# Reading the input by 32 gathers and writing the result by 32 scatters from GpSimd, in place of plain transfers from the sync queue

## The chip, the cores and the metric

One core of one Trainium2 chip runs the whole program. The metric is the device time of one execution in microseconds (us); the time shown for the kernel before is the median of three runs. The engines are PE (matrix multiplication), DVE (vector), ACT (scalar), POOL (GpSimd) and SP (sync, which issues transfers only); a letter q behind a name (SPq) means that engine's instruction queue.

## What is computed

The reference is a decoder of two layers over a float32 input `x` of 32 batches, 128 steps and 128 channels. Six sublayers are added to the input one after the other:

```python
x = x + _L0_attn_ref(_layernorm(x), ...)            # time mixing over the steps, channel mixing
x = x + _L0_xattn_ref(_layernorm(x), ctx, ctx, ...) # attention to 77 context tokens
x = x + _L0_ffn_ref(_layernorm(x), ...)             # eight experts, two chosen per step
x = x + _L1_attn_ref(_layernorm(x), ...)            # state space scan, feed-forward
x = x + _L1_xattn_ref(_layernorm(x), ctx, ctx, ...)
x = x + _L1_ffn_ref(_layernorm(x), ...)             # gated feed-forward in quantised numbers
return x
```

The change touches how `x` comes in and how the last sum goes out, and none of the arithmetic.

## The kernel before, in words

The running sum `x` stays in on-chip memory for the whole program, as `x_res`: 128 partitions, one for each step, and on each partition 32 batches of 128 channels. So one row of 512 bytes in main memory (one batch, one step) is one row of 128 channels on one partition.

The program is a sequence of blocks. Within a block each engine has its own list of instructions, ordered by semaphores; between blocks all engines meet in a barrier. In the trace a block's barrier appears under the line that opens the block: a DRAIN on each engine's queue, which ends when the engine's earlier work is done, and then EVENT_SEMAPHORE steps.

The loading block (`load_block`, L376 on) has three parts. SP issues two transfers for `x` (L381), each of 16 batches, which count 16 on the semaphores `x_loaded[0]` and `x_loaded[1]` when they have landed. ACT issues three transfers for weights and constants (L385 to L387). POOL fills `ones` and one column of `hT` (L391, L392).

The next block, `time_mix_block` (from L460), begins with POOL's five small fills (L463 to L467), with ACT's table load (L575) and its preparation of weights (L577 to L594), and with the statistics of the first layer norm on DVE (`Norm.vector_stats`, L182). There DVE takes one statistic per batch, 32 in all, in the order of the batches; ahead of batch 0 and batch 16 it waits for the half of `x` that holds them. After the 32nd come some small steps on 32 columns (L187 on), two turns by ACT for the seed of an inverse root (L228, L230), the scaling of the first batches (L236), and PE's first transposes (L288).

The last block is `quantised_ffn_block`. Its last stage goes over eight chunks of four batches each (`NIT` is 4 turns of two chunks). For each chunk ACT rounds (L1995), DVE converts 128x1536 numbers (L1922), PE multiplies (L2036), and DVE adds the product to four batches of `x_res` (L1928) and raises `dx`. SP waits for this (`sp.wait_ge(dx.sem, ...)`) and issues one store of those four batches to the output (L2047), and after the eighth it waits for all stores to have landed:

```python
sp.wait_ge(dx.sem, dx.done(it, f"add{p}"))
at = bass.ds((it * 2 + p) * CH, CH)
sp.dma_start(dst[:, at, :], mem.x[:, at, :]).then_inc(stored, 16)
```

POOL has one small fill at the beginning of this block (L1857) and nothing else in it.

Of the kernel before, what the change touches and what calls it, by code (L numbers as in the profile page):

```python
# [13 lines left out]
B, T, C = 32, 128, 128  # L14
S = 77
CH = 4
NCH = B // CH
W = CH * T
NIT = NCH // 2
# [31 lines left out]
class Steps:  # L51
# [5 lines left out]
    def __init__(self, sem, names, ahead=0, base=0):  # L57
        self.sem, self.names, self.ahead, self.base = sem, names.split(), ahead, base
        assert len(set(self.names)) == len(self.names)
# [13 lines left out]
class Memory:  # L73


    def __init__(self, nc, ctx):
        def sb(name, shape, dt=F32):
            return ctx.enter_context(nc.sbuf_tensor(name, shape, dt))

        self.x = sb("x_res", [128, B, C])  # L80
        self.xl = sb("x_norm", [128, B, C])
        self.hT = sb("hT", [128, B, T + 1])
        self.pack = sb("pack", [128, NPACK])
        self.rows = sb("rows", [1, len(ROWS) * C])
        self.b_proj = sb("b_proj", [128, C])
        self.ones = sb("ones", [128, 128])
        self.bn = sb("bn", [128, B, 6])
        self.stats_taken = False
        self.tmp = sb("bn_sums", [128, 5, B])
        self.mean = sb("mean", [128, B])  # L90
        self.rs = sb("rs", [128, 5, B])
        self.ps = ctx.enter_context(nc.psum_tensor("psum", [128, 8 * W], F32))

        self.norm_sems = [ctx.enter_context(nc.semaphore(f"norm_{n}")) for n in ("stats", "seeds")]
        self.norm_counts = [0, 0]
        self.nc = nc
        self.hn = None
        self.attention_sems = {}
# [43 lines left out]
class Norm:  # L142
# [28 lines left out]
    def vector_stats(self, dve):  # L171
        m, d, g, N = self.mem, self.stats, self.seeds, B // 2
        stat, tmp, rs = m.bn, m.tmp, m.rs

        def after(name):
            dve.wait_ge(d.sem, d.done(0, name))

        if not self.taken:
            for n in range(B):
                if self.loaded and n % N == 0:  # L180
                    dve.wait_ge(self.loaded[n // N], 16)
                last = dve.bn_stats(stat[:, n, :], self.src[:, n, :])  # L182
            last.then_inc(d.sem, 1)
            after("bn")


        dve.tensor_tensor(tmp[:, 0, :], stat[:, :, 1], stat[:, :, 4], ALU.subtract).then_inc(d.sem, 1)  # L187
        dve.tensor_tensor(tmp[:, 2, :], stat[:, :, 2], stat[:, :, 5], ALU.add)
        dve.tensor_tensor(tmp[:, 3, :], stat[:, :, 1], stat[:, :, 4], ALU.add).then_inc(d.sem, 1)
        after("diff")  # L190
        dve.scalar_tensor_tensor(tmp[:, 1, :], tmp[:, 0, :], 32.0, tmp[:, 0, :], ALU.mult, ALU.mult).then_inc(d.sem, 1)
        after("sums")
        dve.tensor_scalar(m.mean[:, :], tmp[:, 3, :], 0.5, None, ALU.mult).then_inc(d.sem, 1)
        after("square")
        dve.tensor_tensor(tmp[:, 4, :], tmp[:, 1, :], tmp[:, 2, :], ALU.add).then_inc(d.sem, 1)
        after("var")
        dve.tensor_scalar(rs[:, 0, :], tmp[:, 4, :], 1.0 / C, EPS, ALU.mult, ALU.add).then_inc(d.sem, 1)
        dve.tensor_scalar(rs[:, 3, :], tmp[:, 4, :], 1.0 / C, None, ALU.mult).then_inc(d.sem, 1)

        def newton(out, veps, seeded, y, half, root):  # L200

            dve.wait_ge(g.sem, g.done(0, seeded))
            dve.tensor_tensor(tmp[:, 0, :], out, out, ALU.mult).then_inc(d.sem, 1)
            after(y)
            dve.scalar_tensor_tensor(tmp[:, 1, :], tmp[:, 0, :], -0.5, veps, ALU.mult, ALU.mult).then_inc(d.sem, 1)
            after(half)
            dve.scalar_tensor_tensor(out, tmp[:, 1, :], 1.5, out, ALU.add, ALU.mult).then_inc(d.sem, 1)
            after(root)

        newton(rs[:, 1, :], rs[:, 0, :], "seed", "y", "half", "root")  # L210
        if self.double:
            dve.tensor_tensor(tmp[:, 2, :], rs[:, 3, :], rs[:, 1, :], ALU.mult).then_inc(d.sem, 1)
            after("inner")
            dve.tensor_tensor(tmp[:, 3, :], tmp[:, 2, :], rs[:, 1, :], ALU.mult).then_inc(d.sem, 1)
            after("variance")
            dve.tensor_scalar(rs[:, 4, :], tmp[:, 3, :], EPS, None, ALU.add).then_inc(d.sem, 1)
            newton(rs[:, 2, :], rs[:, 4, :], "seed2", "y2", "half2", "root2")
            dve.tensor_tensor(rs[:, 2, :], rs[:, 2, :], rs[:, 1, :], ALU.mult).then_inc(d.sem, 1)
            dve.scalar_tensor_tensor(rs[:, 3, :], m.mean[:, :], -1.0, rs[:, 1, :], ALU.mult, ALU.mult).then_inc(d.sem, 1)
            after("both")  # L220
# [148 lines left out]
def load_block(nc, mem, ctx, x, pack, rows, b_proj):  # L369


    def sem(n):
        return ctx.enter_context(nc.semaphore(n))

    x_loaded, loaded = [sem("x_loaded0"), sem("x_loaded1")], sem("loaded")
    with nc.Block() as block:  # L376
        @block.sync
        def _(sp):
            for h in range(2):
                at = slice(h * B // 2, (h + 1) * B // 2)  # L380
                sp.dma_start(mem.x[:, at, :], x[at].rearrange("b t c -> t b c")).then_inc(x_loaded[h], 16)  # L381

        @block.scalar
        def _(act):
            act.dma_start(mem.pack[:, :], pack).then_inc(loaded, 16)  # L385
            act.dma_start(mem.rows[:, :], rows).then_inc(loaded, 16)
            act.dma_start(mem.b_proj[:, :], b_proj).then_inc(loaded, 16)  # L387

        @block.gpsimd
        def _(pool):  # L390
            pool.memset(mem.ones[:, :], 1.0)  # L391
            pool.memset(mem.hT[:, :, 0:1], 0.0)  # L392
    return x_loaded, loaded
# [1362 lines left out]
def quantised_ffn_block(nc, mem, ctx, out):  # L1756


    def sem(n):
        return ctx.enter_context(nc.semaphore(f"q_{n}"))  # L1760
# [13 lines left out]
    n = Norm(nc, mem, ctx, "qn", mem.x, whole=True)  # L1774
# [16 lines left out]
    dx = Steps(sem("down_add"), "add0 add1", 1)  # L1791
    de = Steps(sem("down_pe"), "out0 out1", 1)
    magic_set = sem("magic")
    stored = sem("stored")
# [59 lines left out]
    with nc.Block() as block:  # L1854
        @block.gpsimd
        def _(pool):
            pool.memset(consts[:, 0:1], MAGIC).then_inc(magic_set, 1)  # L1857
# [179 lines left out]
                                             wT[:, 2, k * C:(k + 1) * C], start=(k == 0), stop=(k == 2))  # L2037
                    last.then_inc(de.sem, 1)

        @block.sync  # L2040
        def _(sp):
            dst = out.rearrange("b t c -> t b c")
            with sp.Fori(0, NIT) as it:
                for p in range(2):
                    sp.wait_ge(dx.sem, dx.done(it, f"add{p}"))
                    at = bass.ds((it * 2 + p) * CH, CH)
                    sp.dma_start(dst[:, at, :], mem.x[:, at, :]).then_inc(stored, 16)  # L2047
            sp.wait_ge(stored, 16 * NCH)


def build(nc, x, ctx_tokens, pack, rows, b_proj, w_fc, w_proj, v_mask, out):
    with ExitStack() as ctx:
        mem = Memory(nc, ctx)
        x_loaded, loaded = load_block(nc, mem, ctx, x, pack, rows, b_proj)
        with mem.block_memory("time_mix", ARENA):
            time_mix_block(nc, mem, ctx, x_loaded, loaded)
        with mem.kept_memory():
            with nc.sbuf_tensor("scores_split0", [128, SCORE_WORDS], F32R) as split, \
                    mem.block_memory("attention0", ARENA - KEPT_WORDS - SCORE_WORDS):
                attention_block(nc, mem, ctx, 0, v_mask, ctx_tokens, split)  # L2060
            experts_block(nc, mem, ctx, w_fc, w_proj)
            with mem.block_memory("state_space", ARENA - KEPT_WORDS):
                state_space_block(nc, mem, ctx)
            with nc.sbuf_tensor("scores_split1", [128, SCORE_WORDS], F32R) as split, \
                    mem.block_memory("attention1", ARENA - KEPT_WORDS - SCORE_WORDS):
                attention_block(nc, mem, ctx, 1, v_mask, ctx_tokens, split)
        with mem.block_memory("ffn", ARENA):
            quantised_ffn_block(nc, mem, ctx, out)
# [63 lines left out]
```

## Time and profile before

| what | value |
|---|---|
| median of three runs | 1458.87 us (1458.21 to 1461.39) |
| the profiled execution | 1455.28 us |
| its span, first to last instruction | 1453.3 us |
| mean granted TensorE clock | 0.871 |
| moved by DMA over the span | 23.88 MB, mean 16 GB/s |

The profile is of one execution. Its span is 2.0 us shorter than that execution's own device time, and that execution is 3.6 us below the median of the runs. Times in the rows are microseconds from the start of the span unless they are marked ns. A DMA-issuing instruction is shown on the queue of the engine that issues it and does not count as that engine's busy time; how long its data took to land is told apart from it. Idle time of an engine is put down to what released it, as far as semaphore events tell.

### The profile page before, as it was taken

What the parts mean: (1) busy time and instruction counts of PE and PEld (TensorE: products, weight loads), DVE (VectorE), ACT (ScalarE), POOL (GpSimd) and SP (SyncE); (2) the same over time, 40 slices, a digit from 0 to 9 for tenths busy, and PEclk for the clock granted to TensorE, in tenths of its full rate; (3) what the DMA queues carried; (4) which work ended last, traced back from release to release, by engine and by line L of the source; (5) the groups of instructions that cost most, each with busy time, mean ns of one, the idle gap of its engine ahead of it and who ended that gap; (6) DMA issues with size and microseconds to landing.
All of it is one profiled execution on the core that took longest, in us unless ns stands there. A gap on an engine that the chain in (4) does not pass through costs nothing. (4 is left out here: it accounts for less than half of the span.)

```text
span 1453.3 us, 26222 instructions
## 1 busy us (share of the span) xinstructions
PE 1073.9 (74%) x8218; PEld 776.3 (53%) x8218; DVE 1005.5 (69%) x1550; ACT 928.4 (64%) x1481; POOL 296.9 (20%) x357
## 2 busy tenths in 40 slices
PE   2555498869999579999999998653465999849006
PEld 1233276646666258888888886312342766624006
DVE  4466776236666678888888887649758677667894
ACT  2544454647777568888888885583233888737773
POOL 0000000236565510000000000056006667500000
PEclk9867599989999689999999999885686999969558
DMA  4000000011110300000000000000000111000001
GB/s 136 0 0 0 0 1 14 27 36 37 37 35 2 102 15 1 0 0 0 0 0 0 0 1 0 0 0 0 0 23 18 37 37 35 2 1 0 0 0 58
DMA packets 33695, 23.88 MB, mean 16 GB/s; under 512 B 1721, under 2 KB 32473, under 8 KB 33498
## 3 DMA queue, kind: packets, MB, share of 16 engines
q1 hardware_dynamic: 33336, 20.14, 5.0%
q10 hardware_dynamic: 290, 2.85, 0.5%
q8 instruction: 39, 0.64, 0.2%
q14 instruction: 30, 0.25, 0.1%
HBM read 10.80 MB, written 2.10 MB: 9 GB/s over the span
## 5 line engine op out<-in xcount | busy, mean ns | idle before, releaser
L1455 PE MATMUL psum<-experts_split 128*128 128x512 f32 x512 | 203.6, 398 | 2.4 <-DVE experts_split L1367 2.4
L1414 ACT ACTIVATE x_norm<-psum,pack 128x512 f32<-128x512 f32 x256 | 174.0, 690 | 43.1 <-PE psum L1457 42.3
L1456 PE MATMUL psum<-experts_split 128*128 128x512 f32 x512 | 200.1, 391 | 0.0
L1457 PE MATMUL psum<-experts_split 128*128 128x512 f32 x512 | 200.0, 391 | 0.0
L1356 DVE TENSOR_TENSOR x_norm<-x_norm,psum 128x1024 f32<-128x1024 f32 x128 | 156.2, 1221 | 62.5 <-ACT x_norm L1414 53.9
L993 DVE TENSOR_REDUCE attention<-psum 128x16 f32<-128x1232 f32 x64 | 92.3, 1442 | 99.8 <-PE psum L1124 99.8
L1367 DVE TENSOR_TENSOR experts_split<-x_norm,experts_split 128x1024 fp32r<-128x1024 f32 x128 | 155.3, 1222 | 0.2
L1419 ACT ACTIVATE experts_split<-x_norm 128x1024 fp32r<-128x1024 f32 x128 | 135.1, 1062 | 17.0 <-DVE x_norm L1356 16.7
L1073 ACT ACTIVATE attention<-psum 128x512 f32<-128x512 f32 x192 | 110.9, 595 | 35.9 <-PE psum L1131 35.4
L1131 PE MATMUL psum<-pack,attention 128*128 128x128 f32 x768 | 113.2, 284 | 6.6 <-ACT attention L1073 1.6
L1147 PE MATMUL psum<-attention 128*32 128x128 f32 x3072 | 111.6, 278 | 6.4
L1455 PEld LDWEIGHTS psum<-experts_split 128*128 128x128 f32 x512 | 96.6, 189 | 25.0 <-DVE experts_split L1367 3.6
L1456 PEld LDWEIGHTS psum<-experts_split 128*128 128x128 f32 x512 | 96.5, 189 | 21.8 <-issue 1.7
L1054 ACT ACTIVATE attention<-attention 128x1232 f32<-128x1232 f32 x64 | 78.9, 1232 | 45.6 <-DVE attention L996 45.5
L1457 PEld LDWEIGHTS psum<-experts_split 128*128 128x128 f32 x512 | 96.4, 188 | 20.4
L1131 PEld LDWEIGHTS psum<-pack,attention 128*128 128x128 f32 x768 | 83.6, 142 | 30.5 <-issue 16.3
L996 DVE TENSOR_TENSOR attention<-psum,attention 128x1232 f32<-128x1232 f32 x64 | 92.2, 1441 | 2.9
L1147 PEld LDWEIGHTS psum<-attention 128*32 128x32 f32 x3072 | 73.6, 109 | 38.0 <-ACT attention L1073 24.4
L1552 POOL MEMSET state_space<- 128x32 f32 x1 | 0.2, 158 | 389.4 <-SPq L1547 389.4
L949 POOL TENSOR_TENSOR attention<-attention 128x384 f32<-128x384 f32 x64 | 65.0, 1016 | 36.8 <-PE psum L1147 36.6
L927 POOL MEMSET attention<- 128x3072 f32 x2 | 5.3, 2658 | 302.9 <-POOLq L460 240.6
L1847 PE MATMUL psum<-pack,ffn 128*1 128x128 f32 x5 | 1.7, 332 | 87.4 <-DVE ffn L1832 87.4
(288 smaller groups left out, 2131.5 us busy)
## 6 DMA issues: line engine op xcount, KB each, us to landing
pack<-in_pack ACTq DMA_DIRECT2D x1, 2716.0 KB
attention<-attention SPq DMA_DIRECT2D x16, 154.0 KB
attention<-kv SPq DMA_DIRECT2D x16, 154.0 KB
out<-x_res SPq DMA_DIRECT2D x8, 256.0 KB, 2.3
x_norm<-in_w_fc SPq DMA_DIRECT2D x12, 128.0 KB, 2.3
x_norm<-in_w_proj SPq DMA_DIRECT2D x12, 128.0 KB, 2.2
attention<-in_ctx_tokens SPq DMA_DIRECT2D x8, 154.0 KB
attention<-attention SPq DMA_DIRECT2D x8, 104.0 KB
```

The source lines that it names most:

```text
L993: dve.tensor_reduce(by_group(mx[:, n % 2].unsqueeze(2))[:, :, :, 0], scores, AX.X, ALU.max).then_inc(d.sem, 1)
L996: dve.tensor_tensor(by_group(shifted[:, n % 2]), scores, by_group(mx[:, n % 2].unsqueeze(2).broadcast_to([128, H, S])), ALU.subtract).then ...
L1073: act.activation(pT[:, k], bank(4 + (NK * n + k) % 2), ACT.Copy).then_inc(af.sem, 1)
L1131: last = pe.transpose(bank(4 + (NK * n + k) % 2)[:, grp * T:(grp + 1) * T], prob[:, n % 2, grp * GS + 128 * k:grp * GS + 128 * k + 128], m ...
L1147: last = pe.matmul(bank(6 + n % 2)[rows, at:at + T], lhs[:, k, rows], pT[:, k, grp * T:(grp + 1) * T], start=(k == 0), stop=(k == NK - 1))
L1356: dve.tensor_tensor(g, g, bank(4 + e % 2).unsqueeze(1).broadcast_to([128, 2, W]), ALU.mult).then_inc(dw.sem, 1)
L1367: dve.tensor_tensor(hid_lo[:, e % 2, 2 * h:2 * h + 2], g, f(hid_hi[:, e % 2, 2 * h:2 * h + 2]), ALU.subtract).then_inc(dw.sem, 1)
L1414: act.activation(hid[:, e % 2, k], bank(k), ACT.Gelu_apprx_tanh, bias=mem.col("b_fc", e * 4 + k)).then_inc(ag.sem, 1)
L1419: act.activation(hid_hi[:, e % 2, 2 * h:2 * h + 2], hid[:, e % 2, 2 * h:2 * h + 2], ACT.Copy).then_inc(ah.sem, 1)
L1455: pe.matmul(out, w_hi, x_lo, start=start, stop=False)
L1456: pe.matmul(out, w_lo, x_hi, start=False, stop=False)
L1457: return pe.matmul(out, w_hi, x_hi, start=False, stop=stop)
```

## The change

The two transfers from SP into `x_res` are replaced by 32 gathers from POOL, one per batch. Each fetches 128 rows of 512 bytes from `x`, seen as 4096 rows, by row numbers that stand in a new table `row_of` (128 partitions by 32 columns); POOL computes that table first (`iota`) and waits for it. DVE now waits ahead of every batch, for a count that grows by 16 per batch in each half. In the last stage SP's part is gone; POOL waits for each addition and then issues four scatters, one for each batch of the chunk, by the same row numbers, and at the end it waits for 32 of them to have landed. POOL's two fills of the loading block now stand behind the gathers.

```diff
@@ class Memory @@
+        self.row_of = sb("row_of", [128, B], mybir.dt.uint32)
@@ Norm.vector_stats @@
             for n in range(B):
-                if self.loaded and n % N == 0:
-                    dve.wait_ge(self.loaded[n // N], 16)
+                if self.loaded:
+                    dve.wait_ge(self.loaded[n // N], 16 * (n % N) + 16)
                 last = dve.bn_stats(stat[:, n, :], self.src[:, n, :])
@@ load_block @@
-    x_loaded, loaded = [sem("x_loaded0"), sem("x_loaded1")], sem("loaded")
+    x_loaded, loaded, numbered = [sem("x_loaded0"), sem("x_loaded1")], sem("loaded"), sem("numbered")
     with nc.Block() as block:
-        @block.sync
-        def _(sp):
-            for h in range(2):
-                at = slice(h * B // 2, (h + 1) * B // 2)
-                sp.dma_start(mem.x[:, at, :], x[at].rearrange("b t c -> t b c")).then_inc(x_loaded[h], 16)
-
...
         @block.gpsimd
         def _(pool):
+            pool.iota(mem.row_of[:, :], [[T, B]], base=0, channel_multiplier=1).then_inc(numbered, 1)
+            pool.wait_ge(numbered, 1)
+            for b in range(B):
+                pool.indirect_dma_start(mem.x[:, b, :], None, x.rearrange("b t c -> (b t) c"),
+                                        bass.IndirectOffsetOnAxis(mem.row_of[:, b:b + 1], 0)).then_inc(x_loaded[b // (B // 2)], 16)
             pool.memset(mem.ones[:, :], 1.0)
             pool.memset(mem.hT[:, :, 0:1], 0.0)
@@ quantised_ffn_block @@
-        @block.sync
-        def _(sp):
-            dst = out.rearrange("b t c -> t b c")
-            with sp.Fori(0, NIT) as it:
-                for p in range(2):
-                    sp.wait_ge(dx.sem, dx.done(it, f"add{p}"))
-                    at = bass.ds((it * 2 + p) * CH, CH)
-                    sp.dma_start(dst[:, at, :], mem.x[:, at, :]).then_inc(stored, 16)
-            sp.wait_ge(stored, 16 * NCH)
+        @block.gpsimd
+        def _(pool):
+            dst = out.rearrange("b t c -> (b t) c")
+            for it in range(NIT):
+                for p in range(2):
+                    pool.wait_ge(dx.sem, dx.done(it, f"add{p}"))
+                    for b in range((it * 2 + p) * CH, (it * 2 + p + 1) * CH):
+                        pool.indirect_dma_start(dst, bass.IndirectOffsetOnAxis(mem.row_of[:, b:b + 1], 0),
+                                                mem.x[:, b, :], None).then_inc(stored, 16)
+            pool.wait_ge(stored, 16 * B)
```

## Rows read from the trace of the kernel before

**Rows 1.** The page, part 1: busy us (share of span) and instructions per engine.

```profile
PE 1073.9 (74%) x8218; PEld 776.3 (53%) x8218; DVE 1005.5 (69%) x1550; ACT 928.4 (64%) x1481; POOL 296.9 (20%) x357
```

**Rows 2.** Timeline of the start: start us, us, engine, line, operation [idle before, releaser].

```profile
0.75 0.20 POOL L391 MEMSET ones<- 128x128 f32 x1 [0.29 <-POOLq L2126]
0.81 7.79 SPq L381 DMA_DIRECT2D x_res<-in_x  x2
0.89 0.15 POOL L392 MEMSET hT<- 128x32 f32 x1
...
1.74 0.36 ACTq L387 DMA_DIRECT2D b_proj<-in_b_proj  x1
...
9.83 1.28 ACT L575 ACT_TABLE_LOAD   x1 [9.83 <-PEq L376]
11.99 0.20 ACT L577 ACTIVATE time_mix<-pack 128x1 f32<-128x1 f32 x1 [0.88 <-DMA b_proj<-in_b_proj]
...
14.03 3.19 DVE L182 BATCH_NORM_STATS2 bn<-x_res 128x6 f32<-128x128 f32 x16 [14.03 <-DMA x_res<-in_x]
...
15.44 0.98 ACT L594 ACTIVATE time_mix<-pack,time_mix 128x128 f32<-128x128 f32 x3
17.44 3.19 DVE L182 BATCH_NORM_STATS2 bn<-x_res 128x6 f32<-128x128 f32 x16 [0.22 <-DMA x_res<-in_x]
...
21.71 0.23 ACT L228 ACTIVATE rs<-rs 128x32 f32<-128x32 f32 x1 [5.29 <-DVE rs L197]
```

**Rows 3.** The loading block's barrier (L376): duration ns min/median/max, first and last start us.

```profile
L376 POOLq DRAIN  x1: 329/329/329, 0.8 to 0.8; - x1
...
L376 SPq DRAIN  x1: 371/371/371, 8.7 to 8.7; - x1
L376 SPq EVENT_SEMAPHORE  x1: 17/17/17, 9.2 to 9.2; - x1
...
L376 DVEq EVENT_SEMAPHORE  x1: 21/21/21, 9.2 to 9.2; - x1
```

**Rows 4.** SP's two transfers of x (L381), same columns, and their landing.

```profile
L381 SPq DMA_DIRECT2D x_res<-in_x x2: 932/3672/6412, 0.8 to 2.2; - x2
...
DMA to landing us min/median/max: 13.2/14.2/15.2
```

**Rows 5.** Timeline of the last stage, DVE: additions (L1928, eight) and conversions (L1922).

```profile
1430.81 0.75 DVE L1928 SCALAR_TENSOR_TENSOR x_res<-psum,ffn,x_res 128x512 f32 x1 [4.21 <-PE psum L2036]
...
1434.32 0.95 DVE L1922 TENSOR_SCALAR ffn<-ffn 128x1536 f32<-128x1536 f32 x1
...
1445.02 0.95 DVE L1922 TENSOR_SCALAR ffn<-ffn 128x1536 f32<-128x1536 f32 x1
...
1449.58 0.75 DVE L1928 SCALAR_TENSOR_TENSOR x_res<-psum,ffn,x_res 128x512 f32<-128x512 f32 x1 [1.93 <-PE psum L2036]
```

**Rows 6.** SP's eight stores of the result (L2047), columns as in rows 3, and landing.

```profile
L2047 SPq DMA_DIRECT2D out<-x_res x8: 378/379/432, 1431.8 to 1450.6; - x8
...
DMA to landing us min/median/max: 2.3/2.3/2.3
```

**Rows 7.** The end of SP's wait for the stores, ahead of the last barrier (L1854).

```profile
L1854 SPq COMPARE_BRANCH  x1: 38/38/38, 1452.9 to 1452.9; - x1
```

**Rows 8.** The chain that ended last, its last piece but one: start us, us, what.

```profile
1425.14 24.42 PE psum L2036 x192
```

**Rows 9.** Passes of POOL over data: L943 by form (mean ns), others min/median/max ns.

```profile
L943 POOL TENSOR_TENSOR scores_split<-attention,pack 128x308 fp32r<-128x308 f32 x32 | 22.6, 706 | 0.0
...
L1558 POOL TENSOR_TENSOR state_space<-state_space x8: 1092/1093/1330, 944.0 to 967.4; 128x512 f32 x8
...
L1569 POOL TENSOR_TENSOR x_res<-x_res,state_space x8: 2003/2004/2009, 980.4 to 1015.9; 128x512 f32 x8
...
L934 POOL TENSOR_TENSOR x_res<-x_res,attention x8: 2349/2360/4660, 259.6 to 1108.6; 128x1024 f32 x8
```

**Rows 10.** Timeline of one stretch in which DVE and POOL meet.

```profile
1108.38 2.71 DVE L986 TENSOR_TENSOR x_norm<-kv,attention 128x2464 f32<-128x2464 f32 x1
...
1108.63 4.66 POOL L934 TENSOR_TENSOR x_res<-x_res,attention 128x1024 f32 x1 [1.81 <-DVE x_norm L236]
```

## The prediction

> **What bounds the kernel now.** The page's busy shares come first [rows 1]: PE is busy 74% of the span, DVE 69%, ACT 64% and POOL 20%, and none fills it. The change touches two stretches only, so the averages price nothing; the two ends of the timeline do.
>
> At the start [rows 2], SP's two issues for x occupy its queue from 0.81 to 8.60 us, the second of them for 6.41 us [rows 4]. POOL's two fills and ACT's three issues are over by 2.1 us. The loading block ends in a barrier of all engines: SP drains at 8.7 us, and everybody passes at 9.2 us, POOL having drained since 0.8 [rows 3]. So SP's issuing sets the barrier today. Then another wait ends last: x itself lands 13.2 and 15.2 us after issue [rows 4], DVE's 32 row statistics (16 per half) run from 14.03 to 20.63 us with 0.22 us of waiting inside, and the chain DVE, ACT, DVE, PE follows [rows 2]. Between the barrier and the statistics lie 4.8 us in which DVE only waits for data. A later barrier eats this slack first.
>
> At the end [rows 5], eight additions of 128x512 leave DVE from 1430.81 to 1449.58 us, about 2.68 us apart (18.77 / 7). Each gives SP one store of 256 KB, which occupies it for 0.38 us and lands 2.3 us after issue [rows 6]; the last is issued at 1450.6, SP's wait ends at 1452.9 [rows 7], the span at 1453.3. The chain that ended last [rows 8] is PE's 24.42 us of multiplications and the last addition; the stores hide under it, except the last.
>
> **The change, part by part.** Call p the time that POOL is taken by one gather or scatter of 128 rows. The trace has none: no DMA in it is issued by POOL. Bounds from the nearest rows: below, SP's 0.38 us per store [rows 6], and lower still the 0.15 to 0.20 us of POOL's fills [rows 2], if POOL only handed the work on; above, POOL's slow 128x512 pass of 2.00 us [rows 9] and its 128x1024 pass of 2.36 us. Nothing excludes a small gain at the cheap end. Between them I take POOL's ordinary 128x512 pass, 1.09 us [rows 9]: a gather by row number is work of POOL's own, which must make an address and a length for 128 sources and 128 targets, 512 words, and 512 elements is what that pass covers per partition. It is a choice by likeness, and the largest uncertainty here.
>
> The Trainium skill, "DMA: Bandwidth & Descriptors", section "Specifications", gives about 1 us to the first byte for DMAs from GpSimd and about 0.6 us for those from sync; by 1.0 us the sum below would be 38 us. No row here shows it.
>
> *Front.* Removed: SP's 7.79 us of issuing. Added on POOL, ahead of its fills: one count of 128x32, as dear as the fill of that shape (0.15 us [rows 2]), a wait on itself, and 32 gathers. Queued behind the gathers on POOL are the two fills (0.29 us together), then the barrier, and for the barrier all engines wait. POOL ends at 0.75 + 0.15 + 32p + 0.3 = 1.2 + 32p. The barrier comes 0.6 us after the last engine is done (8.60 to 9.2 [rows 2, 3]): 1.8 + 32p = 36.7 us. I give DVE 0.5 us to its first statistic, about as ACT's 0.6 us from the barrier to its table load; the statistics take 6.4 us without the wait, so they end at 8.7 + 32p = 43.6 us instead of 20.63: **+23.0 us** (32p - 11.9). The 32 gathers therefore cost less than their 34.9 us: what they give back is SP's issuing and the slack behind the barrier.
>
> Costed at nothing in this part: the landing of the last gather (issued some 1 us before the barrier, needed by the 32nd statistic some 6.7 us after it, so 2.3 us is hidden; without that cover it would cost 2.3). The waits of DVE on each batch (32 where there were 2; 0.02 us each as DVE's barrier step [rows 3], hidden behind statistics of 0.2 us pace, at worst 0.7 us in all). ACT's preparation, 9.83 to 16.42 us less 0.88 us for data: 0.6 + 5.7 us after the barrier, ahead of its first seed, which comes 1.08 us after the statistics. The load of the weights on ACT's queue, alone on the DMA engines at first and finished before either. SP's empty queue: nothing else waits there at either end.
>
> *Tail.* SP's eight stores become 32 scatters on POOL, four behind each wait for an addition; POOL has nothing else in this stage. Where 4p is under 2.68 us, that is p under 0.67, POOL keeps pace with DVE and only the last four count. With 1.09 us it needs 4.4 us per addition, falls behind from the first, and from 1431.8 us on runs without a gap: 1431.8 + 32p, then 2.3 us landing and 0.4 us to the end as now [rows 6, 7]: 1469.4 against 1453.3, **+16.1 us** (32p - 18.8). The engine that bounds the tail is then POOL, and PE and DVE end under it.
>
> *DVE beside POOL.* A POOL pass that normally takes 2.36 us took 4.66 us when DVE's long pass of 2.71 us had begun just before it [rows 9, 10]: it was held for 2.3 of the 2.46 us that this pass still had. In the tail five of DVE's 0.95 us conversions (1434.32 to 1445.02 us [rows 5]) fall among the scatters. If each holds POOL as that pass did, this is 5 x 0.95 = **+4.8 us**; at the front DVE is idle beside the gathers. The row shows it for a DVE pass with two inputs and a POOL pass that reads; the conversion has one input but goes through 1.6 elements per ns where that pass went through 0.9 (1536 in 0.95 us, 2464 in 2.71 us), and POOL's side here is unlike a pass over data. I take the whole, with 0 as the other end.
>
> The Trainium skill, "SBUF — State Buffer", section "Who interferes with whom", says that a one-input pass of DVE in a two-port mode locks GpSimd out entirely and that this also stops the writing of descriptors. By it the term is 4.8 us, without it 0; the trace agrees for the pass of 4.66 us only.
>
> **Sum.** 23.0 + 16.1 + 4.8 = 43.9 us, in short 64p - 30.7 + 4.8. The profiled execution took 1455.28 us, 2.0 above its span and 3.6 below the median of 1458.87; a shift of the span is added to the median: 1502.8 us. About 0.2% (2.9 us) is what a measurement can tell from no change.
>
> **Rivals.**
> (a) *No hold of POOL by DVE in the tail:* +39.1, 1498.0 us. For it: the held pass is another kind on both sides. Chance 0.20.
> (b) *POOL is quick*, near its 128x308 pass of 0.71 us [rows 9]: front +10.8, tail +3.9 as it just fails to keep pace, sum +14.7, 1473.6 us. Chance 0.10.
> (c) *POOL only hands the rows on, as SP does* (not slower): at 0.38 us per gather the barrier comes at 14.0 us and the statistics end at 20.9, +0.3; in the tail four scatters stand for one store at the end, 4 x 0.38 - 0.38 = +1.1. Sum +1.4, 1460.3 us, no change; at 0.15 us x would land as now, and the waits by single batches could give back up to 3 us. It decides at p = 0.37 in front and 0.67 behind. For it: SP's stores of 512 rows show that issuing can be cheap. Against: those are regular rows from another engine, and these are looked up one by one. Chance 0.05. The Trainium skill, "DMA: Bandwidth & Descriptors", section "Anatomy of one DMA — SWDGE (gpsimd) path", calls the making of descriptors small and puts most of about 2 us into the landing; by that alone this rival would hold, and no row here bears it out for POOL.
> (d) *Slow lookups*, p = 2.00 us as POOL's slow pass: 128 - 30.7 + 4.8 = +102, 1561 us. Chance 0.15.
> That the gathers don't hold the barrier (generation going on behind it) is no full rival: DVE would then follow the landings, 1.2 + 32p + 2.3 plus 0.3 us for the last statistic, 38.7 us instead of 43.6; 4.9 us less, inside the range.
>
> **How the numbers follow.** The forecast has 0.50, (a) 0.20, (b) 0.10, (c) 0.05, (d) 0.15. The range runs from p = 0.77 without the hold (+19, 1478) to p = 1.61 with it (+77, 1536): it leaves out (c), half of (b) and two thirds of (d), together 0.2. Slower has 0.95; no change and faster share (c), 0.03 and 0.02.
>
> **What would show it.** POOL's queue solid with 32 gathers from about 1 us; its drain last at the first barrier, near 37 us; the first statistic without a wait for x; the stretch from the statistics to the last addition as long as now. In the tail, POOL's scatters back to back, longer where a DVE conversion overlaps, the last some 14 us after the last addition. Wrong would be: p outside 0.77 to 1.61, statistics waiting for single batches after the barrier, or gaps between scatters while additions are done.

## The result, and the profile after

The changed kernel takes 1516.2 us (median of 4 runs, 1515.06 to 1517.11) against 1459.72 us for the kernel before on the same chip: a ratio of 1.0386, interval 1.0368 to 1.0404, or 56.5 us more. The forecast was 43.9 us more.

The timeline of the changed kernel's start (start us, us, engine, line, operation, idle before and releaser), beside [rows 2]:

```profile
0.87 0.15 POOL L386 IOTA row_of<- 128x32 uint32 x1 [0.40 <-PEq L377]
...
1.66 1.11 POOL L389 DMA_INDIRECT x_res<-in_x,row_of  x1 [0.64 <-POOL row_of L386]
...
3.08 0.96 POOL L389 DMA_INDIRECT x_res<-in_x,row_of  x1 [0.30 <-issue]
4.34 0.95 POOL L389 DMA_INDIRECT x_res<-in_x,row_of  x1 [0.30 <-issue]
...
40.63 0.94 POOL L389 DMA_INDIRECT x_res<-in_x,row_of  x1 [0.30 <-issue]
41.56 0.23 POOL L391 MEMSET ones<- 128x128 f32 x1
41.71 0.18 POOL L392 MEMSET hT<- 128x32 f32 x1
...
45.39 1.28 ACT L575 ACT_TABLE_LOAD   x1 [45.39 <-PEq L377]
45.59 6.29 DVE L183 BATCH_NORM_STATS2 bn<-x_res 128x6 f32<-128x128 f32 x32 [45.59 <-PEq L377]
...
51.91 0.21 DVE L188 TENSOR_TENSOR bn_sums<-bn 128x32 f32<-128x32 f32 x1
```

POOL makes each gather in 0.95 us and then sits 0.30 us idle, put down to "issue", before the next: they follow each other every 1.25 us, all 32 of them, with no exception after the first. DVE's 32 statistics are one merged piece that waits for the barrier (PEq L377) and for no batch of x. They end at 51.9 us instead of 20.6: 31.2 us later.

The first barrier (L377 now), columns as in [rows 3]:

```profile
L377 SPq DRAIN  x1: 7/7/7, 0.8 to 0.8; - x1
...
L377 POOLq DRAIN  x1: 15482/15482/15482, 29.1 to 29.1; - x1
...
L377 DVEq EVENT_SEMAPHORE  x1: 21/21/21, 44.7 to 44.7; - x1
```

SP has nothing to do and drains at 0.8 us. POOL's queue, which runs ahead of the engine, comes to its drain at 29.1 us, while gathers are still to be made, and leaves it at 44.6 us, which is 2.7 us after the last fill's end (41.89). In [rows 3] SP was the last.

The timeline of the last stage, beside [rows 5]:

```profile
1467.74 0.75 DVE L1928 SCALAR_TENSOR_TENSOR x_res<-psum,ffn,x_res 128x512 f32 x1 [4.21 <-PE psum L2036]
...
1468.77 1.49 POOL L2047 DMA_INDIRECT out<-x_res,row_of  x1 [161.31 <-DVE x_res L1928]
...
1473.43 1.58 POOL L2047 DMA_INDIRECT out<-x_res,row_of  x1 [0.30 <-issue]
1473.94 0.95 DVE L1922 TENSOR_SCALAR ffn<-ffn 128x1536 f32<-128x1536 f32 x1
...
1476.58 1.12 POOL L2047 DMA_INDIRECT out<-x_res,row_of  x1 [0.31 <-issue]
1476.63 0.95 DVE L1922 TENSOR_SCALAR ffn<-ffn 128x1536 f32<-128x1536 f32 x1
...
1486.54 0.75 DVE L1928 SCALAR_TENSOR_TENSOR x_res<-psum,ffn,x_res 128x512 f32<-128x512 f32 x1 [1.93 <-PE psum L2036]
...
1508.66 0.96 POOL L2047 DMA_INDIRECT out<-x_res,row_of  x1 [0.30 <-issue]
1509.93 0.96 POOL L2047 DMA_INDIRECT out<-x_res,row_of  x1 [0.30 <-issue]
```

The eight additions still take 18.8 us from first to last start. From the first scatter on POOL waits for none of them: every idle piece before a scatter is the 0.30 us. The scatter at 1473.43 meets a conversion of DVE and takes 1.58 us instead of 0.96, the one at 1476.58 takes 1.12; both end 0.12 us after the conversion that they met. Nineteen scatters start after the last addition has begun, and the last one 23.4 us after it.

The last barrier (L1854), beside [rows 7]:

```profile
L1854 POOLq COMPARE_BRANCH  x1: 38/38/38, 1512.2 to 1512.2; - x1
L1854 POOLq DRAIN  x1: 2674/2674/2674, 1512.3 to 1512.3; - x1
```

POOL's wait for the landings is over at 1512.2 us, and a drain of 2.67 us follows. From the last addition's start to the end of the span it is 28.7 us now and was 3.7: 25.0 us more. The two ends together are 56.2 us; the measured difference is 56.5.

### The profile page after: what moved, and what is told of

The parts are those of the page before. It is cut to its first block and busy times, and to the rows that moved or that the text cites. A ratio compares the mean times of both kernels' runs of the same rounds, so it can differ in the third digit from the quotient of the medians.

```text
span 1515.2 us, 26230 instructions
## 1 busy us (share of the span) xinstructions
PE 1078.2 (71%) x8218; PEld 778.4 (51%) x8218; DVE 1005.7 (66%) x1550; ACT 928.5 (61%) x1481; POOL 360.5 (24%) x422
## 3 DMA queue, kind: packets, MB, share of 16 engines
q0 software_dynamic: 2048, 4.20, 0.9%
## 5 line engine op out<-in xcount | busy, mean ns | idle before, releaser
L2047 POOL DMA_INDIRECT out<-x_res,row_of x32 | 32.7, 1021 | 170.7 <-DVE x_res L1928 161.3
```

## The experiments

Times are medians, each against runs of the kernel before on the same chip. Runs of that kernel spread over 1455.3 to 1461.7 us.

**Each end alone.** `gathers_only` keeps SP's stores:

```diff
-        @block.gpsimd
-        def _(pool):
-            dst = out.rearrange("b t c -> (b t) c")
...
+        @block.sync
+        def _(sp):
+            dst = out.rearrange("b t c -> t b c")
...
```

> The 32 gathers of the change, but the result stored by SP as before. Theory (POOL makes the gathers one by one, 1.25 us apart, and the first barrier waits for them and for a long POOL drain): the statistics end near 51.9 us instead of 20.6, the rest is as before, so about +31 us, 1491 us. Rival (the change also slows the stages between, 5.7 us by the two profiled executions): about +37 us, 1497 us.

Measured 1491.0 against 1456.3 us, ratio 1.0237 (1.0220 to 1.0254), +34.7 us; its statistics end at 51.8 us. `scatters_only` keeps SP's loads and the two waits on halves:

```diff
-            for b in range(B):
-                pool.indirect_dma_start(mem.x[:, b, :], None, x.rearrange("b t c -> (b t) c"),
...
+        @block.sync
+        def _(sp):
+            for h in range(2):
...
```

> x loaded by SP's two transfers as before, the table of row numbers kept, the result written by the 32 scatters. Theory: only the tail grows, +25 us (scatters about 1.27 us apart, some 2 us of being held by DVE, 2.7 us of POOL drain at the end), 1485 us, and this and the gathers alone add up to the change's +56.5. Rival (the two parts share a cost, such as a first-use price of POOL's DMAs): the two sum to clearly more than 56.5.

Measured 1484.7 against 1456.3 us, ratio 1.0185 (1.0168 to 1.0202), +28.3 us. Each part is some 3 us dearer than the end that it changes (31.2 and 25.0), and they sum to 63. The intervals are wide (32.0 to 37.0 and 24.5 to 29.4 us), so the sum does not stand clear of 56.5. That left a question: do the stages between the two ends grow too? In the profiled executions they took 1410.1 us before and 1415.8 after. It is answered with `late_start` below.

**What in a gather costs.** `plain_pool` makes the same 32 reads and 32 writes from POOL without row numbers:

```diff
-                pool.indirect_dma_start(mem.x[:, b, :], None, x.rearrange("b t c -> (b t) c"),
-                                        bass.IndirectOffsetOnAxis(mem.row_of[:, b:b + 1], 0)).then_inc(x_loaded[b // (B // 2)], 16)
+                pool.dma_start(mem.x[:, b, :], x[b]).then_inc(x_loaded[b // (B // 2)], 16)
...
-                        pool.indirect_dma_start(dst, bass.IndirectOffsetOnAxis(mem.row_of[:, b:b + 1], 0),
-                                                mem.x[:, b, :], None).then_inc(stored, 16)
+                        pool.dma_start(out[b], mem.x[:, b, :]).then_inc(stored, 16)
```

> The same 32 reads and 32 writes of 64 KB from POOL at the same places, as plain transfers without row numbers. Theory (the price is POOL's making of 128 sources and 128 targets): 0.8 to 1.25 us apart, 1490 to 1516 us. Rival (the price is looking up the row numbers): a few tenths of a us each as SP's, 1460 to 1470 us.

Measured 1471.6 against 1456.3 us, ratio 1.0104 (1.0087 to 1.0122), +15.2 us. This was my theory's miss, and 1.6 us above the rival's range: making 128 sources and targets is not the price. POOL's DMA queue carried 2048 packets and 4.20 MB in this kernel as in the change. Its reads (duration ns min/median/max, first and last start us), and four of its writes:

```profile
L386 POOL DMA_DIRECT2D x_res<-in_x x32: 534/534/681, 1.3 to 17.7; - x32
...
1446.15 2.28 POOL L2042 DMA_DIRECT2D out<-x_res  x4 [0.48 <-DVE x_res L1924]
```

A read takes 0.53 us, with no idle time between. The row numbers make it 0.95 and add the 0.30 us. At the tail four plain writes take 2.28 us, under the 2.68 us between additions, so there POOL keeps pace and waits for DVE (0.48 us in the row); a drain of 2.68 us stands at the end all the same.

`plain_sp` issues the same small transfers from SP:

```diff
+        @block.sync
+        def _(sp):
+            for b in range(B):
+                sp.dma_start(mem.x[:, b, :], x[b]).then_inc(x_loaded[b // 8], 16)
...
+                if self.loaded and n % 8 == 0:
+                    dve.wait_ge(self.loaded[n // 8], 128)
...
+                        sp.dma_start(out[b], mem.x[:, b, :]).then_inc(stored, 16)
```

> The same 32 reads and 32 writes of 64 KB as plain transfers from SP, DVE waiting by groups of 8 batches. Theory (POOL's work is the price, not the small transfers): SP issues each in 0.3 to 0.4 us, 1457 to 1463 us. Rival (64 KB transfers cost by themselves, 32 instead of 2 and 8): 1480 us and more.

Measured 1463.7 against 1456.3 us, ratio 1.0053 (1.0035 to 1.0072), +7.3 us, just over what I had given it.

```profile
L380 SPq DMA_DIRECT2D x_res<-in_x x32: 386/432/1635, 0.8 to 17.5; - x32
```

SP issues until 17.9 us instead of 8.6, the barrier comes at 18.3 us, and the statistics end at 25.4. So of the 56.5 us about 7 are the small transfers, 8 more POOL in place of SP, and 41 the row numbers.

`half_gathers` starts from `gathers_only` and fetches the last 16 batches in halves, by a second table that also begins on the first partition:

```diff
+            for b in range(B // 2, B):
+                for h in range(2):
+                    col = b + h * (B // 2)
+                    pool.indirect_dma_start(mem.x[h * 64:h * 64 + 64, b, :], None, x.rearrange("b t c -> (b t) c"),
+                                            bass.IndirectOffsetOnAxis(mem.row_of[0:64, col:col + 1], 0)).then_inc(x_loaded[1], 16)
```

> As the gathers alone, but the last 16 batches are gathered in halves of 64 rows, 32 instructions instead of 16. If POOL's price goes by rows, the halves are about 0.63 us apart and the time is that of the gathers alone, 1491 us. If it goes by instruction, they stay 1.25 us apart and the time is +20 us, 1511 us. I expect mostly by instruction with a part by rows: 0.9 to 1.1 us apart, +9 to +15 us.

Measured 1508.2 against 1456.7 us, ratio 1.0339 (1.0318 to 1.0360), and 17.1 us more than `gathers_only`, which ran on another chip; the statistics end at 71.7 us, 19.9 later. Its halves, POOL's last fill behind them, and POOL's drain:

```profile
L395 POOL DMA_INDIRECT x_res<-in_x,row_of x32: 893/900/904, 21.9 to 59.2; - x32
...
60.28 0.17 POOL L398 MEMSET hT<- 128x32 f32 x1
...
L377 POOLq DRAIN  x1: 16317/16317/16317, 48.1 to 48.1; - x1
```

64 rows take 0.90 us where 128 take 0.945: 0.7 ns per row, the rest by instruction, and the gap of 0.30 us stays. The halves follow every 1.205 us, where I had expected 0.9 to 1.1: almost wholly by instruction. The 32 halves take 18.6 us more than 16 whole gathers; the other 1.3 of the 19.9 us are a longer drain of POOL (below).

**The barrier.** `gathers_late` moves the gathers into the next block, where DVE waits for them by groups of eight:

```diff
@@ load_block @@
-            for b in range(B):
-                pool.indirect_dma_start(mem.x[:, b, :], ...
@@ time_mix_block @@
             pool.memset(wneg[:, 3:4], BONUS_CAP).then_inc(init.sem, 1)
+            for b in range(B):
+                pool.indirect_dma_start(mem.x[:, b, :], ...
```

> The change with its gathers moved behind the first barrier, into the next block on POOL, after its five small fills; DVE waits by groups of 8 batches. Theory (the barrier and the 2.7 us drain ahead of it add to the gathers' own time): the barrier falls to about 3 us, the statistics follow the landings and end near 46 us instead of 51.9, about 6 us less than the change, 1510 us. Rival (the time is the gathers' alone and the drain costs nothing): the statistics still end near 51 us, 1515 us.

Measured 1510.9 against 1456.7 us, ratio 1.0364 (1.0342 to 1.0386). That is +54.1 us where the change had +56.5 on its chip; the two intervals overlap, so the gain is read from the trace:

```profile
3.45 1.12 POOL L466 DMA_INDIRECT x_res<-in_x,row_of  x1 [0.67 <-issue]
...
42.32 0.94 POOL L466 DMA_INDIRECT x_res<-in_x,row_of  x1 [0.30 <-issue]
...
44.71 1.65 DVE L183 BATCH_NORM_STATS2 bn<-x_res 128x6 f32<-128x128 f32 x8 [8.38 <-DMA x_res<-in_x,row_of]
46.39 0.21 DVE L188 TENSOR_TENSOR bn_sums<-bn 128x32 f32<-128x32 f32 x1
```

DVE now waits for the data itself, 8.38 us before its last group, and ends 5.5 us earlier although the gathers begin 1.8 us later.

**Where the stages between stand.** `after_again` is the change unedited, and `late_start` the kernel before with a late first barrier and no DMA from POOL:

```diff
+            for i in range(15):
+                pool.memset(mem.xl[:, 0:24, :], 0.0).then_inc(filled, 1)
+                pool.wait_ge(filled, i + 1)
```

> The change once more, beside the kernels of this call on one chip. Its two ends cost 31.2 and 25.0 us by the profile, 56.2 together; if the stages between cost nothing, +56 us against the kernel before; if they cost some 3 us, as the parts measured alone would have it (34.7 and 28.3 us, 63.0 together), +60 us.

> The kernel before, with 15 fills of 128x3072 by POOL (on memory that is written again before it is read) ahead of the first barrier and no DMA by POOL: the barrier comes near 42 us, as late as with the gathers. If a late barrier is all that the gathers cost at the front, the statistics end near 49 us, the stages between take 1410 to 1411 us as in the kernel before, and the time is +28 us. If a late start by itself makes the stages between longer (PE idle for longer ahead of its first work), they take 1413 to 1416 us here too, +31 to +34 us. If only POOL's DMAs make them longer, 1410.

`after_again`: 1516.1 against 1458.3 us, ratio 1.0400 (1.0383 to 1.0418), +57.8. `late_start`: 1485.3 us, ratio 1.0188 (1.0172 to 1.0204), +27.0; its statistics end at 49.2 us, 28.5 later:

```profile
42.89 6.29 DVE L182 BATCH_NORM_STATS2 bn<-x_res 128x6 f32<-128x128 f32 x32 [42.89 <-PEq L377]
```

By the medians, then, the start alone accounts for all of it. Its profiled execution has 1415.5 us between the ends, but that execution took 1489.0 us, 3.7 above its own median. The 1410 to 1417 us that single profiles show there are differences between executions; the changed kernel's stages between cost nothing that these runs can tell (some 3 us either way).

**The drain.** `one_scatter` gives POOL one batch early in the last stage, `last_scatter` one batch at its very end; SP writes the rest, and POOL waits for everything:

```diff
+            pool.wait_ge(dx.sem, dx.done(0, "add0"))          # last_scatter: done(NIT - 1, "add1")
+            pool.indirect_dma_start(dst, bass.IndirectOffsetOnAxis(mem.row_of[:, 0:1], 0),
+                                    mem.x[:, 0, :], None).then_inc(scattered, 16)
+            pool.wait_ge(scattered, 16)
+            pool.wait_ge(stored, 16 * NCH)
```

> As before, but for batch 0 of the result, which one scatter from POOL writes early in the last stage; POOL then waits for SP's last store, so its drain comes after everything has landed. Theory (a block in which POOL issued a DMA pays a drain of 2.7 us at its end, whenever the DMA was): +2.7 us, 1462.5 us, the drain in the profile near 2.7 us. Rival (the drain waits for a recent DMA only): drain under 0.4 us, no change, 1460 us.

> As before, but batch 31 of the result, in the last chunk, is written by one scatter from POOL after the last addition, the rest by SP. If POOL's drain is long after any recent DMA of its own, it is 2.7 us here and the time +4 us (1.6 us of making, landing 2.9, drain 2.7, against 2.3 and 0.4). If it takes many DMAs to make it long, it is under 0.4 us and the time +1.5 us.

Measured 1458.5 against 1456.7 us, ratio 1.0008 (0.9995 to 1.0020), and 1458.2 against 1458.3 us, ratio 0.9996 (0.9984 to 1.0008): no difference in either. POOL's drain in the second:

```profile
L1858 POOLq DRAIN  x1: 130/130/130, 1457.2 to 1457.2; - x1
```

0.13 us in both. So the long drain does not come with every POOL DMA, nor with a recent one. It was 2.67 or 2.68 us at the end wherever 32 had been issued in the block, plain or by number. In `half_gathers` 48 were issued in the loading block, with as many rows in all as the 32 of the change; there the drain ends at 64.4 us, 4.0 us after the last fill's end (60.45), where 32 had given 2.7. These three counts (1, 32 and 48) make some 0.08 us per DMA issued in the block, by instruction and not by row. What POOL does in this time, after all data have landed, stays open.

**DVE beside the gathers.** Both kernels add 16 passes of DVE over 128x1536 to the loading block of the change, with one input or with two, on memory that nothing reads before it is written again. Each ran once (1523.7 and 1525.8 us against 1458.3), and the reading is from the trace:

```diff
+            for i in range(16):
+                dve.tensor_scalar(mem.xl[:, 16:28, :], mem.xl[:, 0:12, :], 1.0, None, ALU.mult).then_inc(zeroed, 1)
+                dve.wait_ge(zeroed, i + 2)
```

> The change, with 16 DVE passes of 128x1536 with one input, each about 0.95 us, added beside the gathers (on memory that is written again before it is read). If one-input passes of this speed hold POOL for their whole length, the gathers beside them take up to 0.95 us longer each and the last gather ends some 10 to 15 us later. If they hold it only when they were first at the port: a mixture, 3 to 8 us. If not at all: no change of the 40.0 us from the first to the last gather.

```profile
3.06 15.93 DVE L384 TENSOR_SCALAR x_norm<-x_norm 128x1536 f32<-128x1536 f32 x16
...
6.48 1.69 POOL L398 DMA_INDIRECT x_res<-in_x,row_of  x1 [0.30 <-issue]
8.47 1.68 POOL L398 DMA_INDIRECT x_res<-in_x,row_of  x1 [0.30 <-issue]
...
46.31 0.94 POOL L398 DMA_INDIRECT x_res<-in_x,row_of  x1 [0.30 <-issue]
```

The last gather starts at 46.31 us instead of 40.63: 5.7 us for 15.9 us of passes. A gather beside them takes 1.68 us instead of 0.95. For two inputs the edit is `tensor_tensor(..., mem.xl[:, 0:12, :], mem.xl[:, 4:16, :], ALU.add)`:

> The same with 16 DVE passes of 128x1536 with two inputs, about 1.7 us each, instead. If a two-input pass holds a gather as it held POOL's pass of 4.66 us in the kernel before, the last gather ends 10 to 25 us later. If the gathers only write through the shared port and two inputs occupy only its reading side: no change of the 40.0 us.

```profile
3.06 28.70 DVE L384 TENSOR_TENSOR x_norm<-x_norm 128x1536 f32<-128x1536 f32 x16
...
9.56 1.50 POOL L398 DMA_INDIRECT x_res<-in_x,row_of  x1 [0.30 <-issue]
11.36 1.49 POOL L398 DMA_INDIRECT x_res<-in_x,row_of  x1 [0.30 <-issue]
...
49.12 0.94 POOL L398 DMA_INDIRECT x_res<-in_x,row_of  x1 [0.30 <-issue]
```

The last gather starts 8.5 us later for 28.7 us of passes, 0.55 us per gather: less than my lower figure for a full hold, and not nothing.

As shares of the passes these are 36% and 30%, but the hold itself is not a share. The one-input passes follow each other every 1.00 us and the gathers beside them every 1.99 us, two passes; the two-input passes follow every 1.79 us and the gathers beside them every 1.79 us, one pass. In the traces every gather of 1.68 us ends 0.12 us after the end of a pass, and every gather of 1.49 us ends 0.82 us after one. Of the six lengthened scatters in the change's tail, four end 0.12 us after a conversion's end and two 0.83 and 0.91 us after one. Once in that tail, at 1471.28, it was the conversion that took longer (1.01 us), and the scatter kept its 0.97. So, where POOL is held, it stands still until the pass that is running ends, at one of two points of a gather: some 0.13 us into it (0.95 less 0.82), beside passes of both kinds, and 0.12 us before its end, beside one-input passes alone. What a pass costs is what is left of it when POOL comes to such a point. What POOL does at the two points is not shown.

The Trainium skill, "SBUF — State Buffer", section "Who interferes with whom", has a one-input pass in a two-port mode lock GpSimd out for its whole length; it has a pass with two inputs contend with a GpSimd instruction that reads SBUF, and gives, as inferred, that such a pass leaves descriptor writing alone. The trace agrees that a hold lasts to the end of the pass, and that two-input passes hold a gather, which reads its row numbers from SBUF. They held it at one point only, so the trace speaks neither for nor against the inferred part: which point reads and which writes no run here shows.

No version tried beats the kernel before.

## Why the prediction came out as it did

The direction, the engine and both places were as forecast: POOL's queue solid from the start, its drain the last at the barrier, the statistics without a wait for x, scatters back to back to the end. The sizes were 12.3 us short at the two ends, and the terms of the sum were off in both directions.

**p, the price of a gather.** Taken as 1.09 us by likeness to a pass over 512 words; measured 1.25 us at the start (39.9 us from the first start to the last end, for 34.9) and 1.265 at the end (40.2 for 34.9 without DVE's hold). That is +5.0 and +5.3 us. The likeness itself was wrong: `half_gathers` shows a price by instruction, hardly by rows, and in `plain_pool` a transfer with as many packets takes 0.53 us. That 1.09 came within 0.18 us of the pace is luck. Part of p was also no work of POOL's but the idle 0.30 us between instructions, which a duration taken from a pass over data could not hold.

**The barrier.** Given 0.6 us after the last engine, as SP's had been; it came 2.8 us after POOL's last fill, and at the end POOL's drain put 3.0 us between the last landing and the end of the span, where 0.4 stood. These +2.2 and +2.6 us are a term that the sum did not have; the runs above put it at some 0.08 us for each DMA of the block. POOL's drain in [rows 3], 0.33 us, had no DMA of its own ahead of it.

**Smaller terms of the start.** The first gather began at 1.66 us instead of 0.9 (+0.8: the table's start and 0.64 us of waiting for it), DVE's first statistic 0.9 us behind the barrier instead of 0.5 (+0.4). The statistics themselves, the waits by batch costed at nothing, and the landing of the last gather (2.5 us, hidden) were as forecast. Start: 23.0 + 0.8 + 5.0 + 2.2 + 0.4 - 0.1 = 31.3 us; the trace has 31.2.

**DVE's hold.** Taken whole, 4.8 us; the six scatters that met conversions were longer by 1.9 us together, 0.15 of it the first one's start. That is 2.9 too much. That POOL waits for the end of DVE's pass was right. The wrong step was to count the whole 0.95 us of each conversion: a scatter paid only what was left of one when it came to one of its two points, 0.15 to 0.6 us. [rows 10] shows the same, 2.3 us held of the 2.46 us left, but for a pass of POOL over data and a DVE pass with two inputs; of passes with one input it says nothing.

**The landing.** I added 2.3 us after the last scatter was made; a scatter's landing counts from its start (2.2 us), so only 1.3 us came after its 0.96: 1.0 us too much. `last_scatter` shows the same from the other side, +0.3 us where 1.5 was expected. Tail: 20.9 + 5.3 - 2.9 - 1.0 + 2.6 = 24.9 us; the trace has 25.0.

**The rivals.** That the tail is held by DVE not at all fell, as did the quick POOL and the slow lookups of 2.00 us: p lies between. The rival that POOL only hands the rows on fell furthest: a scatter took POOL 0.96 us where SP needed 0.38 for four times the rows. The Trainium skill, "DMA: Bandwidth & Descriptors", section "Anatomy of one DMA — SWDGE (gpsimd) path", calls the making of descriptors small beside the landing. The trace does not agree: the making was 0.96 us of the 2.2 us that a scatter took to land, and in a row of 32 the making and its gaps are nearly all of the time, as the landing is paid once. The aside that the gathers might not hold the barrier fell too, as POOL's drain was its last. Put behind the barrier (`gathers_late`), they ended the statistics 5.5 us earlier, near the 4.9 us of the aside, but in part by luck: the 5.5 us include the long drain of 2.7 us, which the sum did not have, less a start 1.8 us later.

## What to carry to other kernels

Price a DMA from GpSimd by instruction and by pace: count the instructions, multiply by the distance between two starts, and add the drain of its engine where a barrier follows (here some 0.08 us for each DMA of the block). A transfer whose addresses follow a regular pattern should not go by row numbers, and if it must, put it behind a barrier that doesn't need it, so that its consumer waits for data and not for the engine that issues. Where a price is found by likeness to another instruction, ask first whether that one's price goes by size.

## What was not expected of the hardware

- A gather of 64 rows took 0.90 us and one of 128 rows 0.945, with 0.30 us idle after either; a plain transfer of 128 rows from POOL took 0.53 us with no gap.
- POOL's drain took 2.67 us after all 32 of its transfers had landed, and 0.13 us after a single one; with 48 in the block it ended 4.0 us after POOL's last work.
- One-input and two-input passes of DVE both delay the making of gathers, to 1.68 and 1.49 us instead of 0.95: each such gather ended 0.12 or 0.82 us after the end of a pass.
- SP needed 0.43 us (median) for a plain write of 64 KB (`plain_sp`) and 0.38 us for one of 256 KB [rows 6], so between these the price did not rise with size; its two reads of 16 batches, though, took 0.93 and 6.41 us [rows 4].
